# Scatter rounds beside ten groups of cells, and more of them beside the sort

## The chip, the cores and the metric

One NeuronCore of a Trainium2 chip runs the whole program. Its engines are TensorE (matrix products), VectorE, ScalarE, GpSimd and SyncE; each has its own instruction queue, and they wait for each other on semaphores. SyncE, ScalarE and GpSimd also issue DMA transfers. The metric is the device time of one execution in microseconds.

## What is computed

The reference is a graph network of four layers over 3125 nodes and 103125 edges. Each layer is followed by a residual addition and a layer norm. Cut to what matters here:

```python
def _L0_gnn_ref(H, row, col, num_nodes):
    norm = jnp.sqrt(jnp.sum(H * H, axis=1, keepdims=True))
    Hn = H / jnp.maximum(norm, EPS)
    scores = jnp.sum(Hn[row] * Hn[col], axis=1)
    ...
    attn = e / s[row]
    out = jax.ops.segment_sum(attn[:, None] * H[col], row, num_segments=num_nodes)
    return out
x = _layernorm(x + _L0_gnn_ref(x, src, dst, 3125), axis=-1)
x = _layernorm(x + _L1_gnn_ref(x, edge_index, edge_attr_32, ...), axis=-1)
x = _layernorm(x + _L2_gnn_ref(x, L2_gnn_W, edge_weight, src, dst, edge_type_8), axis=-1)
x = _layernorm(x + _L3_gnn_ref(x, edge_index, edge_weight1, ...), axis=-1)
```

The edges are first brought into the order of their destinations: the scatter described below writes each edge's attributes and scalars to its place in a table in memory, and layers 1 to 3 read the table.

## The kernel before, in words

**The stages.** The nodes form 25 tiles of 128. Layer 0 needs, for each pair of tiles (a "cell"), the exponentials of all cosines between the nodes of both, and how often each pair of nodes occurs as an edge. Up to about 600 us the kernel sorts the edges' keys by cells (VectorE, `sort_keys`, in 18 merge steps m; from m = 8 on, TensorE turns the keys twice in each step, line 878) and, beside that, computes all cosines (TensorE, L867) and their exponentials (ScalarE, L1079) in 125 chunks, which SyncE stores (L621). The chunks are spread over the turns of the keys by `CHUNKS_BESIDE`: nearly all turns of odd number have some, those of even number have none after the first.

**The cell stage.** Then 378 groups of four sorted tiles run through a pipeline (`cell_sweep`). Per group SyncE loads four blocks of exponentials (L651, into a ring of `EXPO_RING` = 8 slots), after it has read their addresses from a table into registers (L656, 32 addresses once per round of 8 groups). ScalarE makes the one-hots of the sources (L1099, L1105), VectorE those of the destinations (L1738), TensorE counts (L896, 4 products), VectorE weighs the counts with the exponentials (L1747), TensorE sums (L904, 8 passes of float32), VectorE adds (L1755). The loop's body holds `CELL_UNROLL` = 16 groups.

**The scatter rounds.** Beside all that, 54 rounds bring the edges into order. A round has three blocks j of five columns. VectorE ranks a round's edges in eight small instructions (`rank_step`, L1393 to L1413) and signals the positions. Loads bring the attributes into `attr_in` (three slots), 127 partitions from one part of the input and the last partition from another (`load_last`, in the first 17 rounds alone). ScalarE packs each block (`pack`, L1071 to L1073) into one of three slots of `row1`, once the loads are there and the scatter that last used the slot has landed. GpSimd issues 15 scatters per round, one per column (L552), as packs come.

**Where the rounds stand.** Twelve rounds (`EARLY`) stand in the sort: VectorE ranks them at m = 1, 5 and 8 to 17 (`RANK_BESIDE`), ScalarE packs two of them in the first turn and one behind the exponentials of each turn 1, 3, ... 19, and SyncE loads for the next one. ScalarE's queue is in order: a pack that waits holds the exponentials behind it, and TensorE's cosines wait for exponentials two chunks back. The other 42 rounds stand beside eight groups of cells each: VectorE ranks round r + `EARLY` in the groups of round r (one part of seven per group), ScalarE packs the one before it behind groups 1, 3 and 5 and loads the next behind groups 2, 4 and 6 (its own queue, L1118). SyncE waits at groups 1, 3 and 5 for the pack (L664, L665) and loads the last partition or signals that there is none.

Of the kernel before, what the change touches and what calls it, by code (L numbers as in the profile page):

```python
# [21 lines left out]
P = 128  # L22
# [3 lines left out]
G = 4  # L26
# [15 lines left out]
NSC = 3  # L42
# [35 lines left out]
CELL_ROUND = 8  # L78
CELL_UNROLL = 2 * CELL_ROUND
NC = NBLK // NSC * RANK_PARTS  # L80
RANK_BESIDE = (1, 5, *range(8, 18))
EARLY = len(RANK_BESIDE)
# [6 lines left out]
EXPO_RING = CELL_ROUND  # L89
CHUNKS_BESIDE = [24, 8, 0, 8, 0, 8, 0, 9, 0, 9, 0, 10, 0, 11, 0, 11, 0, 11, 0, 11, 0, 5, 0]  # L90
# [7 lines left out]
def gnn_kernel(nc, x, src, dst, attr, etype, ew, ew1, w1s, w1d, w1e, w2b, wi, wh, xw_w,  # L98
# [7 lines left out]
    with ctx:  # L106
# [324 lines left out]
        def cell_sweep(e, step, beside, rounds):  # L431
# [17 lines left out]
            for t in range(rounds // 2 * U, (rounds // 2 + 1) * U):  # L449
                peeled(t, True)  # L450
            assert rounds % 2 == 0 and rounds // 2 + 1 == NC // U - 1
            for t in range((NC // U - 1) * U, NC + 3):
                peeled(t, False)
# [129 lines left out]
        def _(sp):  # L583
# [27 lines left out]
            def load_attr(q, j):  # L611
                if q:
                    sp.wait_ge(s_pack, q * NSC + (j + 1 - NSC))
                cols = ds((q * NSC + j) * (CB * FE), CB * FE)
                sp.dma_start(attr_in[0:EP - 1, j, :], at_v[:, cols]).then_inc(s_at[j], 16)
                load_last(q, j)
# [14 lines left out]
            for turn in range(len(CHUNKS_BESIDE)):  # L631
# [6 lines left out]
                if turn == 0 or (turn % 2 == 1 and r < EARLY - 1):  # L638
                    r += 1
                    for j in range(NSC):  # L640
                        load_attr(r, j)
# [11 lines left out]

            def cell_round(r, attr, last, groups=CELL_ROUND):

                at_blocks = nc.values_load_multi_w_load_instructions(  # L656
                    code_blocks[0:1, ds(r * (CELL_ROUND * G), groups * G)], engines=[mybir.EngineType.SP], min_val=0,
                    max_val=(NT * NT - 1) * P * P * 4,
                    skip_runtime_bounds_check_because="the codes are clamped to the last block when they are written")[1]
                for c in range(groups):  # L660
                    load_expo(Group(r * CELL_ROUND + c, c, 0), c, at_blocks[c * G:(c + 1) * G])
                    if attr and c in (1, 3, 5):
                        q, j = r + EARLY - 1, c // 2
                        sp.wait_ge(s_pack, q * NSC + (j + 1 - NSC))  # L664
                        sp.nop(nofuse=True)  # L665
                        if last:
                            load_last(q, j)
                        else:
                            sp.sem_inc(s_last[j], 16)
            cell_round(0, False, False)  # L670
            with sp.Fori(1, LAST_ROUNDS - EARLY + 1) as q:
                cell_round(q, True, True)
            with sp.Fori(LAST_ROUNDS - EARLY + 1, CELL_ROUNDS + 1) as q:
                cell_round(q, True, False)
            with sp.Fori(CELL_ROUNDS + 1, NC // CELL_ROUND) as q:
                cell_round(q, False, False)
            cell_round(NC // CELL_ROUND, False, False, NC % CELL_ROUND)
# [368 lines left out]
        def _(act):  # L1046
# [13 lines left out]
            def pack(r, j):  # L1060
                act.wait_ge(s_at[j], r * 16 + 16)
                act.wait_ge(s_last[j], r * 16 + 16)
# [19 lines left out]
            for turn in range(len(CHUNKS_BESIDE)):  # L1082
# [6 lines left out]
                if turn == 0 or (turn % 2 == 1 and r < EARLY):  # L1089
# [31 lines left out]
            def beside(r, c):  # L1121
                if c in (1, 3, 5) and not (isinstance(r, int) and (r == 0 or r > CELL_ROUNDS)):
                    pack(r + EARLY - 1, c // 2)
                if c in (2, 4, 6) and not (isinstance(r, int) and r >= CELL_ROUNDS):
                    load_attr(r + EARLY, c // 2 - 1)
# [205 lines left out]
        def _(dve):  # L1331
# [193 lines left out]
            def sort_keys():  # L1525
# [119 lines left out]
                for m in range(1, 19):  # L1645
                    parts = 2 if m == 17 else KPARTS
                    end = parts * 4 * P
                    if m in RANK_BESIDE:
# [527 lines left out]
```

## Time and profile before

| | us |
|---|---|
| median of 3 runs | 6202.66 (6198.01 to 6204.29) |
| the profiled execution | 6203.27 |
| its span | 6201.5 |
| VectorE busy over the span | 4197.5 (68%) |
| TensorE busy | 4357.8 (70%) |
| GpSimd busy | 4184.4 (67%) |
| ScalarE busy | 2589.0 (42%) |

Busy time does not count the instructions by which a queue issues DMAs, waits or reads registers. SyncE has such instructions only: it never shows as busy, and has to be read from its queue, written SPq. In a row of the order of time, the bracket at the end tells how long the engine was idle before the instruction and what ended that. The chain is followed back from the last instruction: at each step to what released it, or to the instruction before it on its engine. PE is TensorE, DVE VectorE, ACT ScalarE, POOL GpSimd. The program's names for buffers that share memory are mixed in the rows: `big` holds the exponentials, `sort_a` the stage of cosines, `qT_all` the keys, `edges_by_destination` the table of edges.

### The profile page before, as it was taken

How to read it: one execution, taken by the hardware profiler on the slowest of the kernel's cores; microseconds unless marked ns; L12 is line 12 of the kernel's file. 1: busy time of each engine (PE TensorE's matmuls, PEld its weight loads, DVE VectorE, ACT ScalarE, POOL GpSimd, SP SyncE). 2: the span in 40 equal slices, each digit the busy share in tenths (PEclk: the TensorE clock that was granted, in tenths of full speed). 3: DMA queues.
4: the chain of work that ended last, by engine and by line, in shares of the span. 5: the costliest groups of instructions: out<-in, count | busy, mean ns of one | idle time of the engine just before them, and what ended most of it. 6: DMA issues, size and time to landing. Idle time of an engine off the chain costs nothing.

```text
span 6201.5 us, 153414 instructions
## 1 busy us (share of the span) xinstructions
PE 4357.8 (70%) x34827; PEld 3735.9 (60%) x34828; DVE 4197.5 (68%) x13075; ACT 2589.0 (42%) x8398; POOL 4184.4 (67%) x4299
## 2 busy tenths in 40 slices
PE   2544898889666666663333335888888888888887
PEld 2222888889556555543333334777777677777776
DVE  7998777777666666634434445777777767777776
ACT  0322787878333333331111112444444434444443
POOL 0553677774577777727777775777777757777774
PEclk9776555555555556555555555555555555555555
DMA  3433455544222222221111112111111311111113
GB/s 127 117 101 102 129 139 129 130 130 117 36 41 41 40 41 40 40 53 26 26 26 26 26 26 26 26 26 26 26 26 26 25 23 26 26 26 26 26 26 22
DMA packets 595918, 328.88 MB, mean 53 GB/s; under 512 B 222328, under 2 KB 529585, under 8 KB 595820
## 3 DMA queue, kind: packets, MB, share of 16 engines
q0 software_dynamic: 137024, 129.39, 12.2%
q1 hardware_dynamic: 442668, 188.07, 11.7%
q10 hardware_dynamic: 16128, 10.24, 0.6%
q8 instruction: 46, 0.75, 0.1%
q14 instruction: 52, 0.43, 0.0%
HBM read 245.12 MB, written 82.18 MB: 53 GB/s over the span
## 4 chain that ended last, share of the span: by engine, by line
PE 26%; POOL 26%; issue 22%; DVE 12%; DMA 8%; SPq 3%; ACT 1%; DVEq 1%; POOLq 0%; ACTq 0%
POOL xg L575 26%; PE PS L904 8%; DMA xg<-conv_nodes,gidx 7%; PE PS L793 5%; PE PS L784 3%; SPq L651 3%; DVE qT_all L1532 2%; DVE qT_all L1533 2%; PE PS L896 2%; PE PS L774 1%; PE PS L816 1%; PE PS L1007 1%; PE PS L802 1%; DMA xg<-relation_nodes,gidx 1%; DVE big L1497 1%
## 5 line engine op out<-in xcount | busy, mean ns | idle before, releaser
L575 POOL DMA_INDIRECT xg<-conv_nodes,gidx x1808 | 1709.2, 945 | 651.6 <-issue 463.6
L552 POOL DMA_INDIRECT edges_by_destination<-row,slot_i x810 | 874.0, 1079 | 608.6 <-ACT slot_i L1073 385.0
L575 POOL DMA_INDIRECT xg<-relation_nodes,gidx x832 | 785.0, 944 | 349.7 <-issue 246.5
L575 POOL DMA_INDIRECT xg<-source_part,gidx x832 | 808.7, 972 | 292.5 <-issue 252.6
L1837 DVE TENSOR_TENSOR OUT<-OUT,PS 128x65 f32 (+1 forms) x1664 | 369.8, 222 | 769.7 <-PE PS L1007 548.3
L793 PE MATMUL PS<-xg,sort_b 128*128 128x66 f32 x3616 | 879.3, 425 | 3.6 <-DVE sort_b L1919 3.6
L1007 PE MATMUL PS<-xg,sort_b 128*128 128x64 f32 x1664 | 408.5, 427 | 642.2 <-DMA xg<-relation_nodes,gidx 362.2
L793 PEld LDWEIGHTS PS<-xg,sort_b 128*128 128x128 f32 x3616 | 812.9, 330 | 43.6 <-issue 31.1
L1007 PEld LDWEIGHTS PS<-xg,sort_b 128*128 128x128 f32 x1664 | 370.4, 328 | 680.9 <-issue 638.0
L904 PE MATMUL PS<-qT_all,xg 128*128 x3024 | 729.4, 423 | 30.0 <-DVE xg L1747 25.5
L904 PEld LDWEIGHTS PS<-qT_all,xg 128*128 128x128 f32 x3024 | 688.4, 333 | 47.5 <-issue 47.1
L952 PE MATMUL PS<-node,sort_b 128*128 x2496 | 341.7, 230 | 374.8 <-ACT fT L1250 374.7
L952 PEld LDWEIGHTS PS<-node,sort_b 128*128 128x128 bf16 x2496 | 254.7, 108 | 437.0 <-issue 407.6
L1099 ACT ACTIVATE big<-iota_h,lo_s 128x128 bf16<-128x128 bf16 x1512 | 479.1, 387 | 28.7 <-DVEq L1732 25.4
L1865 DVE TENSOR_TENSOR sort_b<-PS,xg 128x264 f32<-128x264 f32 x452 | 195.5, 433 | 404.7 <-DMA xg<-conv_nodes,gidx 398.2
L784 PE MATMUL PS<-node,sort_b 128*128 x5424 | 447.3, 242 | 15.9 <-ACT sort_b L1176 1.8
L784 PEld LDWEIGHTS PS<-node,sort_b 128*128 128x128 bf16 x5424 | 351.5, 125 | 120.7 <-issue 95.2
L774 PE MATMUL PS<-ident_h,OH 128*128 128x128 bf16 x2640 | 392.8, 303 | 11.9 <-DVE OH L1827 11.9
L1176 ACT ACTIVATE sort_b<-PS 128x512 bf16<-128x512 bf16 x660 | 380.4, 576 | 17.8 <-PE PS L774 17.8
L1747 DVE TENSOR_TENSOR xg<-PS,big 128x512 f32<-128x512 f32 x378 | 258.9, 685 | 162.8 <-PE PS L896 100.2
L1919 DVE TENSOR_TENSOR sort_b<-OH,wgt 128x512 f32<-128x512 bf16 x452 | 313.4, 693 | 64.3 <-ACT wgt L1199 44.5
L1855 DVE CUSTOM_DVE_ANT_0 sort_b<-PS,sort_b,ref_old 128x512 f32<-128x512 f32 x452 | 338.4, 749 | 27.0 <-issue 15.6
(348 smaller groups left out, 8778.4 us busy)
## 6 DMA issues: line engine op xcount, KB each, us to landing
big<-edges_by_source SPq DMA_DIRECT2D x1512, 64.0 KB
edges_by_source<-sort_a SPq DMA_DIRECT2D x125, 320.0 KB, 2.9
xg<-conv_nodes,gidx POOLq DMA_INDIRECT x1808
edges_by_destination<-feat SPq DMA_DIRECT2D x1, 15688.0 KB, 44.6
rows<-edges_by_destination SPq DMA_DIRECT2D x208, 74.0 KB
xg<-source_part,gidx POOLq DMA_INDIRECT x832
xg<-relation_nodes,gidx POOLq DMA_INDIRECT x832
edges_by_destination<-row,slot_i POOLq DMA_INDIRECT x810
```

What stands on the lines that cost most here:

```text
L552: pool.indirect_dma_start(out=t_edge1[:, :], in_=row1[:, j, c * RF:(c + 1) * RF], in_offset=None, out_offset=bass.IndirectOffsetOnAxis(ap= ...
L575: pool.indirect_dma_start(out=xg[:, g.ring, j, cols], out_offset=None, in_=table[:, :], in_offset=bass.IndirectOffsetOnAxis(ap=gidx[:, g.r ...
L774: last = tr(bank_h(bank)[:, tile(j)], OH[:, g.ring, j, :], ident_h[:, :])
L784: last = mm(banks(0)[:, j * q.K:(j + 1) * q.K], OHT[:, g.ring, tile(j)], node3[:, ds(b * (3 * q.K) + part_ * q.K, q.K)], start=(part_ == 0 ...
L793: last = mm(banks(6 + g.par)[:, 0:NV], OHW[:, g.ring, tile(j)], xg[:, g.ring, j, VAL:XW_], start=(j == 0), stop=(j == G - 1))
L904: last = mm(banks(4 + g.par)[:, 0:NV], cellw[:, g.par, tile(j)], qT_all[:, ds(at_d[j], NV)], start=(j == 0), stop=(j == G - 1))
L952: mm(o, OHT[:, g.ring, tile(j)], node3[:, ds(b[j] * (3 * D) + part_ * D, D)], start=(part_ == 0), stop=False)
L1007: last = mm(banks(6 + g.par)[:, j * D:(j + 1) * D], OHW[:, g.ring, tile(j)], xg[:, g.ring, j, VAL:VAL + D], start=True, stop=True)
L1099: last = A(off_source[:, g.par, tile(j)], iota_h[:, :], ACT.Square, bias=lo_s[:, ds(g.k * G + j, 1)])
L1176: A(OHT[:, g.ring, :], bank_h(1)[:, 0:S], ACT.Copy).then_inc(q.ohT.sem, 1)
L1837: V.tensor_tensor(o, o, banks(6 + g.par)[:, j * width:(j + 1) * width], ALU.add).then_inc(q.acc.sem, 1)
L1855: V.tensor_tensor_reduce(out=sm, in0=banks(4 + g.par), in1=pen[:, g.par, :], scale=1.0, scalar=ref_old[:, pm], op0=ALU.add, op1=ALU.max, a ...
```

## The change

A round of cells has ten groups in place of eight, the loop's body 20, and the ring of exponentials ten slots. SyncE reads the addresses in two halves of five groups (20 each). Eighteen rounds stand in the sort in place of twelve: the ranks at m = 1 and 5, one each at m = 8 to 11, two at 12, one at 13, two at 14, one at 15, two at 16, one at 17 and three at 18; the packs in the first turn (two) and in the 16 turns of `ROUNDS_BESIDE`, of which 8, 12, 16, 20 and 22 have no exponentials. 36 rounds are left in the cell stage, with packs behind groups 1, 4 and 7 and loads behind 2, 5 and 8. All 17 rounds with a last partition now stand in the sort, so SyncE does not wait for packs in the cell stage any more and loads nothing but exponentials there, and packs of later rounds don't wait for `s_last`.

```diff
-CELL_ROUND = 8
+CELL_ROUND = 10
 CELL_UNROLL = 2 * CELL_ROUND
-NC = NBLK // NSC * RANK_PARTS
-RANK_BESIDE = (1, 5, *range(8, 18))
-EARLY = len(RANK_BESIDE)
+NC = 378
+ROUNDS_BESIDE = (1, 3, 5, 7, 8, 9, 11, 12, 13, 15, 16, 17, 19, 20, 21, 22)
+RANKS_BESIDE = {1: 1, 5: 1, **{m: sum(min(max(t // 2, 0), 10) == m - 8 for t in ROUNDS_BESIDE) for m in range(8, 19)}}
+EARLY = sum(RANKS_BESIDE.values())
...
+HALF_ROUND = -(-CELL_ROUND // 2)
...
-                load_last(q, j)
+                if q < LAST_ROUNDS:
+                    load_last(q, j)
...
-                if turn == 0 or (turn % 2 == 1 and r < EARLY - 1):
+                if turn == 0 or (turn in ROUNDS_BESIDE and r < EARLY - 1):
...
-            def cell_round(r, attr, last, groups=CELL_ROUND):
+            def cell_round(r, groups=CELL_ROUND):
+
+                def read_blocks(c0):
+                    n = min(HALF_ROUND, groups - c0)
+                    return nc.values_load_multi_w_load_instructions(
+                        code_blocks[0:1, ds(r * (CELL_ROUND * G) + c0 * G, n * G)], engines=[mybir.EngineType.SP], min_val=0,
...
                 for c in range(groups):
-                    load_expo(Group(r * CELL_ROUND + c, c, 0), c, at_blocks[c * G:(c + 1) * G])
-                    if attr and c in (1, 3, 5):
-                        q, j = r + EARLY - 1, c // 2
-                        sp.wait_ge(s_pack, q * NSC + (j + 1 - NSC))
-                        sp.nop(nofuse=True)
-                        if last:
-                            load_last(q, j)
-                        else:
-                            sp.sem_inc(s_last[j], 16)
...
+                    k = c % HALF_ROUND
+                    if k == 0:
+                        at_blocks = read_blocks(c)
+                    load_expo(Group(r * CELL_ROUND + c, c, 0), c, at_blocks[k * G:(k + 1) * G])
+            cell_round(0)
+            with sp.Fori(1, NC // CELL_ROUND) as q:
+                cell_round(q)
+            cell_round(NC // CELL_ROUND, NC % CELL_ROUND)
...
-                act.wait_ge(s_last[j], r * 16 + 16)
+                if isinstance(r, int) and r < LAST_ROUNDS:
+                    act.wait_ge(s_last[j], r * 16 + 16)
...
-                if turn == 0 or (turn % 2 == 1 and r < EARLY):
+                if turn == 0 or turn in ROUNDS_BESIDE:
...
-                if c in (1, 3, 5) and not (isinstance(r, int) and (r == 0 or r > CELL_ROUNDS)):
-                    pack(r + EARLY - 1, c // 2)
-                if c in (2, 4, 6) and not (isinstance(r, int) and r >= CELL_ROUNDS):
-                    load_attr(r + EARLY, c // 2 - 1)
+                if c in (1, 4, 7) and not (isinstance(r, int) and (r == 0 or r > CELL_ROUNDS)):
+                    pack(r + EARLY - 1, c // 3)
+                if c in (2, 5, 8) and not (isinstance(r, int) and r >= CELL_ROUNDS):
+                    load_attr(r + EARLY, c // 3)
...
-                    if m in RANK_BESIDE:
+                    for _ in range(RANKS_BESIDE.get(m, 0)):
                         rank_early(r)
                         r += 1
```

## Rows read from the trace of the kernel before

**Rows 1.** The page: chain that ended last, shares of the span by engine
```profile
PE 26%; POOL 26%; issue 22%; DVE 12%; DMA 8%; SPq 3%; ACT 1%; DVEq 1%; POOLq 0%; ACTq 0%
```

**Rows 2.** Stretches: stretch, its length, busy us of each engine (instructions), granted clock, DMA
```profile
310.00:465.00 155.00, 67.54 (x368) 42.31 (x369) 147.82 (x261) 35.08 (x78) 81.72 (x70) 0.71 0.34 101
1085.00:1240.00 155.00, 133.92 (x734) 130.52 (x734) 115.69 (x246) 124.29 (x378) 119.92 (x116) 0.50 0.50 129
```

**Rows 3.** Waits, 700 to 1480 us: who waited for whom, us in total, times, longest
```profile
POOL edges_by_destination L552 <- issue: 158.3, 519, 0.3
ACT row L1071 <- DMA edges_by_destination<-row,slot_i: 123.9, 39, 4.7
DVE xg L1747 <- PE PS L896: 95.5, 39, 3.9
```

**Rows 4.** Order of time, 939 to 965 us: start, us, instruction, [idle before <-releaser]
```profile
939.55 0.96 POOL L552 DMA_INDIRECT edges_by_destination<-row,slot_i  x1 [0.30 <-issue]
...
943.38 0.34 ACT L1071 ACTIVATE row<-attr_in 128x160 f32<-128x160 f32 x1 [4.34 <-DMA edges_by_destination<-row,slot_i]
...
950.91 1.92 PE L904 MATMUL PS<-qT_all,xg 128*128 x8
...
953.05 1.92 PE L904 MATMUL PS<-qT_all,xg 128*128 x8
...
964.25 0.34 ACT L1071 ACTIVATE row<-attr_in 128x160 f32<-128x160 f32 x1 [4.38 <-DMA edges_by_destination<-row,slot_i]
```

**Rows 5.** Chain, 0 to 3000 us: start, us, SyncE's reads of the addresses
```profile
600.82 2.07 SPq L656
...
742.57 1.90 SPq L656
...
817.58 1.87 SPq L656
```

**Rows 6.** Chain, 798 to 822 us: pieces of one SyncE round
```profile
802.81 0.03 SPq L459
...
804.80 0.05 SPq L664
...
804.97 0.04 SPq L459
...
817.14 0.03 SPq L673
```

**Rows 7.** Line 656, SyncE's read: count, ns min/median/max, first and last start
```profile
L656 SPq TENSOR_LOAD <-xT x48: 532/1874/2070, 600.8 to 1532.2; - x48
```

**Rows 8.** Order of time, VectorE: the cell stage's last addition
```profile
1547.57 0.22 DVE L1755 TENSOR_TENSOR OUT<-OUT,PS 128x66 f32 x1 [1.48 <-PE PS L904]
```

**Rows 9.** Order of time, VectorE: first instruction of a rank step, first behind it
```profile
226.44 0.57 DVE L1393 TENSOR_TENSOR sort_a<-sort_a,vrow 128x390 f32<-128x390 f32 x1
...
231.14 0.43 DVE L1627 COPY qT_all<-PS 128x256 f32<-128x256 f32 x1
```

**Rows 10.** Order of time, sort: GpSimd's first and last scatters
```profile
334.90 1.03 POOL L552 DMA_INDIRECT edges_by_destination<-row,slot_i  x1 [11.43 <-ACT slot_i L1073]
...
401.64 1.06 POOL L552 DMA_INDIRECT edges_by_destination<-row,slot_i  x1 [13.19 <-ACT slot_i L1073]
...
413.42 1.57 POOL L552 DMA_INDIRECT edges_by_destination<-row,slot_i  x1 [0.30 <-issue]
...
423.60 0.96 POOL L552 DMA_INDIRECT edges_by_destination<-row,slot_i  x1 [0.30 <-issue]
```

**Rows 11.** Order of time, ScalarE in the sort: first exponentials after a pack
```profile
354.70 0.70 ACT L1079 ACTIVATE sort_a<-PS 128x640 f32<-128x640 f32 x1 [19.66 <-PE PS L867]
...
569.71 0.70 ACT L1079 ACTIVATE sort_a<-PS 128x640 f32<-128x640 f32 x1 [18.13 <-PE PS L867]
```

**Rows 12.** Order of time, TensorE: a turn of the keys after cosines
```profile
366.81 2.82 PE L878 MATMUL PS<-ident,qT_all 128*128 128x128 f32 x12 [3.05 <-DVE qT_all L1536]
```

**Rows 13.** Line 1532, 188 to 600 us: the sort's exchanges, ns min/median/max
```profile
L1532 DVE TENSOR_TENSOR qT_all<-qT_all x165: 414/958/973, 189.7 to 580.7; 128x768 f32<-128x768 f32 x109, 128x256 f32<-128x256 f32 x43, 128x512 f32<-128x512 f32 x13
```

More of the change, by code:

```diff
@@ L448, in cell_sweep @@
             loop(1, rounds // 2, True)
-            for t in range(rounds // 2 * U, (rounds // 2 + 1) * U):
+            assert rounds % 2 == 0 and (rounds + 1) * CELL_ROUND <= NC
+            for t in range(rounds // 2 * U, NC + 3):
                 peeled(t, True)
-            assert rounds % 2 == 0 and rounds // 2 + 1 == NC // U - 1
-            for t in range((NC // U - 1) * U, NC + 3):
-                peeled(t, False)
         def wait_done(e, count, g, back=0):
@@ L652, in load_expo @@
                         .then_inc(s_expo[slot], 16)
-            def cell_round(r, attr, last, groups=CELL_ROUND):
[L656 to L659, printed above, removed]
-                for c in range(groups):
-                    load_expo(Group(r * CELL_ROUND + c, c, 0), c, at_blocks[c * G:(c + 1) * G])
-                    if attr and c in (1, 3, 5):
-                        q, j = r + EARLY - 1, c // 2
-                        sp.wait_ge(s_pack, q * NSC + (j + 1 - NSC))
-                        sp.nop(nofuse=True)
-                        if last:
-                            load_last(q, j)
-                        else:
-                            sp.sem_inc(s_last[j], 16)
@@ L670, in _ @@
[L670 to L677, printed above, removed]
+            def cell_round(r, groups=CELL_ROUND):
[3 more added lines that the diff above has]
+                        code_blocks[0:1, ds(r * (CELL_ROUND * G) + c0 * G, n * G)], engines=[mybir.EngineType.SP], min_val=0,
+                        max_val=(NT * NT - 1) * P * P * 4,
+                        skip_runtime_bounds_check_because="the codes are clamped to the last block when they are written")[1]
+                for c in range(groups):
+                    k = c % HALF_ROUND
+                    if k == 0:
+                        at_blocks = read_blocks(c)
+                    load_expo(Group(r * CELL_ROUND + c, c, 0), c, at_blocks[k * G:(k + 1) * G])
```

## The prediction, made before the changed kernel was run

> **What bounds the kernel now.** I read the table of stretches first, then the waits, then the order of time inside one round. The chain over the whole run [rows 1] is mostly gathers of the later passes, which the change does not touch. The stages it touches are the sort (about 155 to 600 us) and the cell stage (600.8 to 1547.8 us). In the sort VectorE is busy for 147.8 of 155 us, so it is the bound there and every operation added to it counts in full [rows 2]. In the cell stage no engine is full: TensorE 133.9, ScalarE 124.3, VectorE 115.7, GpSimd 119.9 of 155 us [rows 2].
>
> The waits say why [rows 3]. GpSimd's large idle item is "issue", 158.3 us over 519 scatters, 0.3 us behind each. ScalarE waits 39 times, 123.9 us in all (3.2 us each), for a scatter to land. VectorE then waits 39 times for TensorE. So once a round ScalarE, TensorE and VectorE stand behind the scatter queue. In time [rows 4]: ScalarE's pack at 943.38 waited 4.34 us, the next such pack is at 964.25, a round of 20.87 us for 8 groups. Between stalls TensorE's groups come at 2.14 us (950.91, 953.05), at a granted clock of 0.50, its level of 1.2 GHz. Eight of them are 17.1 us, the other 3.7 are the wait for GpSimd, whose 15 scatters need the 20.8 us.
>
> The next limit is SyncE, which issues four loads per group. From 742.57 to 817.58 it is on the chain and runs freely: four rounds in 75.01 us, 18.75 each, 2.34 per group [rows 5]. It is slower than TensorE's 2.14.
>
> **The change part by part.** I work against the profiled execution, 6203.27 us (span 6201.5); the median of the runs is 6202.66, 0.6 less.
>
> 1. Scatter queue against ten groups. Each loop round now has ten groups for the same 15 scatters. TensorE's ten groups are at least 21.4 us, over GpSimd's 20.8, and SyncE's (part 2) longer still. The packs stand three, three and four groups apart (6.4 us and more), near the 6.9 us that five scatters take, so the stall goes. ScalarE: 124.3 busy us in 155 are 16.7 per round of 20.8; two more groups at 1.9 make 20.5. VectorE: 15.5 and two more at 1.6, 18.7. What is late next is the SyncE queue.
>
> 2. SyncE's round. The pieces of a free round [rows 6]: from the start of one group to the next wait 1.99 (802.81 to 804.80), the wait and semaphore step for a pack 0.17, loop end to read 0.44 (817.14 to 817.58). Check: 8 x 1.99 + 3 x 0.17 + 0.44 + read 1.87 is 18.74, measured 18.75. The change drops the pack steps and reads 20 addresses twice in place of 32 once. A read takes 1.874 us for 32 and 0.532 for the 8 of the tail [rows 7]: 0.056 per address and 0.085 fixed, so 1.20 for 20. Ten groups: 19.9 + 0.44 + 2.40, 22.8 with a little for the second read's arithmetic; 2.28 per group. The 378 groups: 752 of groups, 91 of reads, 18 of loop ends, about 4 for slower reads at the start (2.07 at 600.8, [rows 5]) is 866 from first read to last load. No row shows this read of 20: the bounds are 850 (the second read free, groups at 1.96) and 890 (a read costs 1.87 at any size is 50 more, half of it taken since the row of 532 speaks against it). The last load then lands and is used: about 8 us (4.1 for a landing by [rows 4], a product, TensorE's 1.92 and one further group). Stage after: 874. Before: from the first read at 600.8 to the last addition's end, 1547.57 + 0.22 [rows 5, 8], 947.0. Gain **73 us**.
> Behind this the three early DMAs of one row and three pack waits per round are gone from the first five rounds too; they are in the 947, not in the 866.
>
> 3. Six more rank steps in the sort, one more at steps 12, 14 and 16 and three at step 18. One takes 226.44 to 231.14, 4.70 us [rows 9]. A first rank step covers TensorE's turn of the keys; the added ones cover nothing further, so 6 x 4.70 = **28.2 us** lost. In the cell stage the same work lay in the idle time of a VectorE busy 75%, so nothing is won there for removing it. Bounds 24 to 28.2.
>
> 4. Six more packs (ScalarE), 90 scatters (GpSimd) and 33 loads (SyncE's queue, 18 of them from ScalarE's) in the sort. They cost nothing on their own engines if they end before the next cosines. Queued behind a pack on ScalarE are the exponentials; TensorE's cosines wait for these, the turn of the keys stands behind the cosines, and VectorE waits for the turn. First pair: round 5's scatters begin at 334.90; a round of 15 took 22.9 (401.64 to 424.56) [rows 10]. The next pack's third block needs the last of them landed: a third block that ended at 939.25, 0.3 before the next scatter, released ScalarE by its landing at 943.38 [rows 4], 4.1 us. So ScalarE is free at 357 to 362. The exponentials that follow began at 354.70 after 19.66 idle [rows 11]; the added rank step moves them to 359.4. Behind them TensorE waited 3.05 us for VectorE [rows 12], which covers the rest: 0, at most 3. The later pairs, by the same walk with a round of 22.5 us, come out 4 (step 14), 6 (16) and 7 us (18) ahead: at step 18 scatters of the round before end about 588, the pack waits until 590.5, and the exponentials of 569.71 [rows 11] come at 597.9. SyncE's loads for a round (about 10 us of its queue) stand before the stores of the exponentials, and end at 362 in the first pair, inside a ring of three stores. The final pack ends near 636; the cells' addresses are ready at 628. SyncE starts at 629 regardless, its ring holds ten groups (23 us), so 8 us of ScalarE's lateness cost nothing once TensorE, at 2.14, catches up. Term: 0, bounds 0 to 12.
> Here the trace was weighed against a rule. The exchanges with two inputs from SBUF have a median of 958 ns over the whole sort beside the scatters [rows 13], where a scatter took up to 1.57 us against 0.96 elsewhere [rows 4, 10]: GpSimd gives way, and my 22.9 us hold that. The Trainium skill, SBUF — State Buffer, section on the shared port pair, says that such a VectorE operation and a GpSimd operation reading SBUF lock each other out for the whole instruction. By it the 90 scatters could also hold VectorE.
>
> Sum: 6203.3 - 73 + 28 = 6158, with 2 us of term 4: **6160 us**. Its own range, from the bounds, 6145 to 6192.
>
> **Rivals.**
> A. TensorE, not SyncE, sets the new pace: 378 x 2.14 = 809, 9 for the slower first group of each round, 12 at the ends, 830. That is 117 gained, 28 lost, **6115 us**. For it: in the round of [rows 4] TensorE sets the pace and nobody waits for SyncE. Against: the stalls had let SyncE draw a ring's length ahead; its free rounds are at 18.75 [rows 5].
> B. Slower: the doubled rounds stall the sort. Place: ScalarE's pack in steps 12, 14, 16 and 18. If a scatter round and its landing exceed the distance to the next exponentials by more than the spare time, VectorE stops at the turn. It decides from (73 - 28) / 6 = 7.5 us per added round beyond cover, thus from scatter rounds of about 33 us; uncovered whole, 6 x 22.9, it gives **6295 us**; at 11 us per round 6224. Against it: 22.9 is the longest shown here.
> C. The scatters hold VectorE as they are held. Priced from the rows, each of 90 would add up to the 0.6 us by which a scatter grew, 54: **6214 us**. Against it: the exchanges' longest is 973 ns though 11 rounds of scatters ran beside them [rows 13]. The rule's page is the one named in part 4.
> D. SyncE's read of 20 addresses costs as one of 32, 1.87: 19.9 + 0.44 + 3.74 = 24.1 per ten groups, 50 more in all, the stage 924: 23 gained, 28 lost, **6208 us**, no difference worth the name. Against it: the read of 8 took 0.532 [rows 7]. Half of it, 6185, is inside my own range.
>
> **How the numbers follow.** Forecast 0.74 (all of it between 6145 and 6192), A 0.12, B 0.06, C 0.03, D 0.05. The range takes in A and leaves out B, C and D: **6112 to 6192**. A measurement of this kernel can tell about 0.2% (12 us) from no change. Faster by more than that is below 6190: 0.73 of the forecast and A, 0.85. Within it: 0.01 of the forecast, D and 0.02 of C, 0.08. Slower, above 6215: B and the rest of C, 0.07.
>
> **What would show it.** Right: the read row twice per ten groups at 1.2 us; SyncE on the chain through the whole cell stage with rounds of 22.8; ScalarE's wait for landed scatters gone; VectorE's wait in the cell stage now for the loads; the cells' addresses ready 28 us later; last addition near 1502. Wrong: TensorE without gaps (A); VectorE waiting for TensorE between steps 12 and 18 (B); exchanges over 0.96 us (C); a read of 20 above 1.5 us (D); instruction fetches inside the longer loops, of which the trace of before has none visible in the steady cell stage.

## The result, and the profile after

The median fell from 6203.48 us (of four runs now) to **6154.70 us** (6150.72 to 6157.79): 0.9919 of the time before, 95% interval 0.9903 to 0.9934. The profiled execution took 6154.88 us with a span of 6153.1, against 6203.27 and 6201.5.

The page, chain that ended last, by engine and by line, answers to [rows 1]. TensorE has fallen from 26% to 17%; SyncE's queue has risen from 3% to 9%, almost all of it the issue of the cells' exponentials at line 652.

```profile
POOL 27%; issue 23%; PE 17%; DVE 12%; DMA 9%; SPq 9%; ACT 1%; DVEq 1%; POOLq 0%; ACTq 0%
POOL xg L575 26%; SPq L652 8%; DMA xg<-conv_nodes,gidx 7%; PE PS L787 5%; PE PS L778 3%; DVE qT_all L1527 2%; DVE qT_all L1528 2%; PE PS L1001 1%; PE PS L768 1%; PE PS L810 1%; PE PS L898 1%; SPq L659 1%; PE PS L796 1%; DMA big<-edges_by_source 1%; DMA xg<-relation_nodes,gidx 1%
```

The table of stretches answers to [rows 2]. In the cell stage (the second line) TensorE works 146.6 of 155 us where it worked 133.9, and GpSimd 107.4 where it worked 119.9. In the sort (the first) VectorE is still full, and GpSimd went from 81.7 to 113.5: the moved scatters.

```profile
310.00:465.00 155.00, 61.91 (x324) 37.58 (x330) 146.78 (x257) 36.55 (x93) 113.49 (x94) 0.70 0.36 105
1085.00:1240.00 155.00, 146.58 (x813) 144.32 (x810) 120.08 (x256) 134.00 (x404) 107.44 (x103) 0.50 0.54 138
```

The waits of 700 to 1430 us answer to [rows 3]. ScalarE's line for landed scatters, 123.9 us in 39 waits before, is no longer there. In its place GpSimd waits for ScalarE's packs, and VectorE waits for the loads of the exponentials.

```profile
POOL edges_by_destination L552 <- issue: 134.2, 419, 0.7
DVE xg L1742 <- DMA big<-edges_by_source: 105.4, 99, 3.2
POOL edges_by_destination L552 <- ACT slot_i L1068: 104.0, 58, 3.6
ACT OH L1100 <- PE PS L890: 90.0, 176, 2.2
```

SyncE's read (line 659; it answers to [rows 7]) runs 76 times at a median of 1.20 us:

```profile
L659 SPq TENSOR_LOAD <-xT x76: 754/1202/1404, 630.6 to 1495.5; - x76
```

and in the chain that ended last, from 1021 to 1025 us, SyncE's queue stands without a wait of its own, load after load up to the loop's end and the next read (the view leaves its shortest pieces out); this answers to [rows 6]:

```profile
1021.49 0.33 SPq L652
1021.91 0.38 SPq L652
1022.39 0.39 SPq L652
1022.87 0.39 SPq L652
1023.42 0.12 issue
1023.54 0.07 SPq L669
1023.66 1.20 SPq L659
```

Over the cell stage SyncE's queue holds the chain for 562 of 877 us, where it held it for 198 of 947; TensorE went from 614 to 98.

The order of time on VectorE has the last addition of the cells, 40 us earlier than [rows 8]:

```profile
1507.50 0.22 DVE L1750 TENSOR_TENSOR OUT<-OUT,PS 128x66 f32 x1 [1.48 <-PE PS L898]
```

Where the 48.4 us of span came from, with the cell stage counted from SyncE's first read to the end of the last addition:

```
                         before    after    difference
ahead of the cell stage   600.8    630.6      +29.8
cell stage                947.0    877.1      -69.9
behind it                4653.7   4645.4       -8.3
span                     6201.5   6153.1      -48.4
```

The last 8.3 us lie in code that the change does not touch; the section at the end returns to them.

### The profile page after: what moved, and what is told of

Same layout as the page of the kernel before. It is cut to its first block, busy times and chain, and to the rows that moved or that the text cites. A ratio compares the mean times of both kernels' runs of the same rounds, so it can differ in the third digit from the quotient of the medians.

```text
span 6153.1 us, 153041 instructions
## 1 busy us (share of the span) xinstructions
PE 4335.8 (70%) x34809; PEld 3724.4 (61%) x34828; DVE 4199.3 (68%) x13075; ACT 2583.7 (42%) x8398; POOL 4187.5 (68%) x4299
## 4 chain that ended last, share of the span: by engine, by line
POOL 27%; issue 23%; PE 17%; DVE 12%; DMA 9%; SPq 9%; ACT 1%; DVEq 1%; POOLq 0%; ACTq 0%
POOL xg L575 26%; SPq L652 8%; DMA xg<-conv_nodes,gidx 7%; PE PS L787 5%; PE PS L778 3%; DVE qT_all L1527 2%; DVE qT_all L1528 2%; PE PS L1001 1%; PE PS L768 1%; PE PS L810 1%; PE PS L898 1%; SPq L659 1%; PE PS L796 1%; DMA big<-edges_by_source 1%; DMA xg<-relation_nodes,gidx 1%
```

## The experiments

My theory: at eight groups the scatter queue is late last, and ten groups make SyncE's issuing late last; the moved rounds cost the sort six rank steps and nothing else. Rivals: the moving itself is what gains; TensorE, not SyncE, sets the new pace; the sort pays for the scatters too. The profiled execution of each kernel gave these pieces (us):

```
kernel                          start   cell stage   behind   median of its runs
before                          600.8     947.0      4653.7    6203.5
after                           630.6     877.1      4645.4    6154.7
eight groups, rounds moved      629.8     932.2      4653.2    6219.4
nine groups, rounds moved       630.0     884.5      4650.3    6164.9
three of four loads             629.3     821.7      4649.6    6104.4
addresses read twice            630.2     878.6      4674.6    6165.4
addresses read group by group   629.9     947.5      4673.2    6229.4
two rounds in SyncE's loop      629.5     878.5      4645.7    6154.8
double rounds early in sort     662.5     880.0      4651.8    6188.4
ScalarE loads 4 of 40           629.4     912.7      4644.7    6188.8
ScalarE loads 2 of 40           630.0     848.3      4644.2    6128.1
ScalarE loads 1, two rounds     629.9     877.0      4670.9    6160.5
ScalarE loads 2, read of 20     629.9     842.1      4643.2    6120.5
ScalarE loads 3, read of 20     630.0     907.2      4645.0    6184.2
```

**1. The moving alone.**

```diff
-CELL_ROUND = 10
+CELL_ROUND = 8
-                if c in (1, 4, 7) and ...: pack(r + EARLY - 1, c // 3)
-                if c in (2, 5, 8) and ...: load_attr(r + EARLY, c // 3)
+                if c in (1, 3, 5) and ...: pack(r + EARLY - 1, c // 2)
+                if c in (2, 4, 6) and ...: load_attr(r + EARLY, c // 2 - 1)
```

> The changed kernel with one number undone: eight groups of cells beside a scatter round again (packs behind groups 1, 3, 5 and loads behind 2, 4, 6), with the 18 rounds still moved into the sort. My theory: moving rounds alone buys nearly nothing, because it leaves 36 rounds of eight groups whose period is still set by the scatter queue (three scatters, some 17.4 us as before, 2.17 a group) and the 90 groups without rounds cost SyncE some 2.2 us each: 36 x 17.4 + 90 x 2.2 + 8 = 832 if the scatter queue still bounds, but SyncE's own pace of two half rounds of four reads and loads (4 x 1.99 + 0.44 + 1.0 a half is about 9.4, 18.8 to 20.8 the round by how far reads of 16 and loop end add up) gives 36 x 20.8 + 90 x 2.2 = 947 to 955. I expect the stage at 945 to 955 us and the whole at 6225 to 6245, slower than before by the added rank steps. Rival one, that moving the rounds out is what gains and ten groups do nothing: the same time as the changed kernel, about 6155. Rival two, the scatter queue was never late: the stage as before, 947, the whole 6230. A stage clearly under 900 would speak for the moving.

Measured: 6219.36 us, 1.0023 of before (1.0006 to 1.0039). (The 17.4 us that this text names as the period is wrong, [rows 4] has 20.87; the 945 to 955 were worked from that one.) The stage is 14.8 us shorter than before, and the start 29.0 later. So the moving by itself **loses 14 us**, and ten groups bring the other 55.1 (932.2 to 877.1). The first 288 groups, those beside rounds, were added up 733.5 us after the stage began, and in the kernel before 735.2: the pace beside a round did not change at all. The additions of the 288th group, in the order of time before and in this run:

```profile
1335.77 0.22 DVE L1755 TENSOR_TENSOR OUT<-OUT,PS 128x66 f32 x1 [0.82 <-PE PS L904]
```

```profile
1363.09 0.22 DVE L1750 TENSOR_TENSOR OUT<-OUT,PS 128x66 f32 x1 [0.85 <-PE PS L898]
```

It is the last 90 groups that are faster, here all free of rounds: 198.7 us, 2.21 each, for 211.8 before, when 48 of them stood beside rounds. The ring of exponentials follows the number of groups (`EXPO_RING = CELL_ROUND`), so this run has eight slots too and does not part the ring from the groups; that the scatters and not the ring set its pace is read from the waits. The waits of 700 to 1430 us show the same scatter wait as [rows 3]:

```profile
POOL edges_by_destination L552 <- issue: 142.4, 467, 0.3
ACT row L1066 <- DMA edges_by_destination<-row,slot_i: 125.4, 34, 4.7
```

**2. Nine groups.** `CELL_ROUND = 9`, all else as in the changed kernel.

> Nine groups of cells beside a round in place of ten, rounds moved as in the changed kernel. If SyncE's round is so many groups of 2.0 us and a fixed part for reads and loop ends, a round of nine costs about 20.9 us and the 54 groups that are left about 2.3 each: 36 x 20.9 + 54 x 2.3 + 8 = 885 us of stage, against 877 of the changed kernel, so the whole at 6158 to 6168. If the scatter queue of GpSimd still set the pace at nine, the stage would be that of three scatters a round (over 24 us, 36 x 24 + 54 x 2.3 = 988) and the whole about 6265. If TensorE set it, the stage would not move and the whole would be 6155.

Measured: 6164.91 us, 0.9918 (0.9896 to 0.9940), which the whole time cannot tell from the changed kernel's 0.9919; the stage is 884.5 where 885 was worked out, 7.4 longer. The wait for landed scatters is gone already at nine, but GpSimd has hardly room left, as the same view shows: it waits 19.4 us for packs, where ten groups left it 104.0.

```profile
POOL edges_by_destination L552 <- issue: 158.4, 500, 0.7
DVE xg L1742 <- DMA big<-edges_by_source: 93.1, 109, 3.4
POOL edges_by_destination L552 <- ACT slot_i L1068: 19.4, 15, 3.1
```

Not tried: nine groups with fewer rounds moved. Forty rounds of nine groups would fit as well (360 of 378), with 14 rounds in the sort in place of 18. By these rows that saves four rank steps of 4.78 us, 19 us, for 7.4 us more of stage. If nothing else stalled, it would be some 12 us faster than the changed kernel; this is an estimate, and it leaves out that SyncE would again load the last partition for three rounds.

**3. A quarter less for SyncE to issue.**

```diff
-                for j in range(G):
+                for j in range(G - 1):
                     sp.dma_start(expo_bytes[:, slot, j * 4 * P:(j + 1) * 4 * P], ...
-                    dve.wait_ge(s_expo[slot], uses * (16 * G) + 16 * G)
+                    dve.wait_ge(s_expo[slot], uses * (16 * (G - 1)) + 16 * (G - 1))
```

> The changed kernel with SyncE issuing three of the four loads of exponentials of a group; left out is the fourth block of 128 of each group's weights, so that part of the work isn't fetched. If SyncE's issuing of loads sets the pace of the cells, a group costs it about 0.48 us less, 378 x 0.48 = 181, and the next bound shows before that is used up: TensorE at some 2.15 us a group, a stage of 825 to 840 us and the whole at 6105 to 6118. If TensorE or ScalarE sets the pace already, the time stays at 6150 to 6158.

Measured: 6104.35 us, 0.9828 (0.9798 to 0.9857). The stage fell by 55.4 us to 821.7, with rounds of 21.40, and the stretch shows that TensorE has no gap left:

```profile
1085.00:1240.00 155.00, 155.00 (x872) 155.00 (x871) 130.33 (x273) 142.37 (x427) 113.32 (x110) 0.50 0.45 117
```

So SyncE was late last, and TensorE is next, 55 us behind, at its level of 1.2 GHz (granted 0.50). This run also moves a quarter fewer bytes of exponentials, so alone it does not part issuing from transfer; experiments 4 and 9 do, where the reads change and no transfer does.

**4. SyncE made slower.** First each half round's addresses were read twice:

```diff
                     if k == 0:
+                        read_blocks(c)
                         at_blocks = read_blocks(c)
```

> The changed kernel with SyncE reading each half round's 20 addresses twice in a row before the loads. 76 reads of 1.20 us are added to SyncE and to no other engine. If SyncE is what is late last, all of them show but those of which another engine hides a little: 36 to 40 us of the 91 if TensorE's slack were half, and the full 85 to 91 if SyncE never waits; SyncE's own waits in the stage are few, so I expect 80 to 92 more, the whole at 6235 to 6246. If SyncE has slack behind TensorE or the scatter queue, the time stays within 10 us of 6155.

Measured: 6165.43 us, 0.9916 (0.9894 to 0.9939), nothing of the 80 to 92 us. But line 659 ran 76 times, as in the changed kernel: the reads whose results nobody used had been dropped in the build.

```profile
L659 SPq TENSOR_LOAD <-xT x76: 753/1202/1404, 630.2 to 1496.8; - x76
```

It says nothing on SyncE. It is the changed kernel a second time, and the two ratios, 0.9916 and 0.9919, tell how well a ratio repeats. The two medians, 6165.4 and 6154.7, are 11 us apart, so smaller differences between whole times are read from the stages alone. Then the addresses were read for each group by itself, so that all reads are used:

```diff
-                    if k == 0:
-                        at_blocks = read_blocks(c)
-                    load_expo(..., at_blocks[k * G:(k + 1) * G])
+                    load_expo(..., read_blocks(c))
```

> Nothing left out: SyncE reads the addresses of each group by itself, four at a time, in place of 20 at a time, so that no read is dead and dropped. By the fixed and the per-address part of a read (0.085 and 0.056 us) a read of 4 takes 0.31 us: 378 x 0.31 = 117 against 76 x 1.20 = 91 us. If SyncE is late last all through the cell stage, 26 us more, and a little for the address arithmetic of each group: the stage at 900 to 915, the whole at 6176 to 6195. If SyncE has slack, no difference (within 5 us of 6155). If a read costs nearly the same at any size, as the rival with 1.87 us had it, 378 x 1 us and over would be added, above 6400.

Measured: 6229.37 us, 1.0045 (1.0029 to 1.0061); the stage 947.5, 70 more, where I had 23 to 38. The read itself was right, 0.299 us for 0.31:

```profile
L659 SPq TENSOR_LOAD <-xT x378: 295/299/508, 629.9 to 1570.0; - x189
```

From one read to the next it is 2.42 us inside a round, against 1.99 for a group without a read: 0.30 of the 0.43 is the read, 0.13 the arithmetic around it. 378 x 0.43 less the 91 us of the long reads is 71. The bytes and the loads are the same. Nearly every microsecond given to SyncE comes out in the time, so it has no slack.

**5. A longer loop body for SyncE.**

```diff
-            with sp.Fori(1, NC // CELL_ROUND) as q:
-                cell_round(q)
+            with sp.Fori(0, NC // CELL_ROUND // 2) as q:
+                cell_round(q * 2 + 1)
+                cell_round(q * 2 + 2)
```

> Nothing left out: the changed kernel with two rounds in SyncE's loop body, 18 loop ends fewer of 0.44 us. If SyncE is late last, 8 us less, 6145 to 6149; if it isn't, 6150 to 6158; if the longer body is fetched anew in the loop, above that.

Measured: 6154.81 us, 0.9917 (0.9902 to 0.9933), no gain. The chain of waits at the end of the doubled body, from the end of the last load to the next read:

```profile
1022.60 0.04 issue
1022.68 0.04 issue
1022.72 0.04 SPq L669
1022.76 0.21 issue
1022.98 0.08 SPq L669
1023.06 0.04 issue
1023.16 1.20 SPq L659
```

That is 0.57 us, where the single body has 0.40 (1022.87 + 0.39 to 1023.66 in the chain of the changed kernel), and the seam inside the doubled body, which has no branch, still takes 0.17. Two rounds thus pay 0.74 in place of 0.80, 1 us in the whole stage. The estimate had forgotten the part that stays, and the branch of the longer body is dearer; why, these runs don't tell.

**6. Four loads of forty to ScalarE.**

```diff
-                for c in range(groups):
+                for c in range(min(groups, CELL_ROUND - 1)):          # SyncE
             def beside(r, c):                                         # ScalarE
+                if c == 3 and not (isinstance(r, int) and r >= NC // CELL_ROUND):
+                    load_expo(r, CELL_ROUND - 1)
```

> Nothing left out: ScalarE issues the four loads of the tenth group of each round, behind the round's group 3, and SyncE those of the other nine. SyncE's round is then 22.9 - 2.0 = 20.9 us for ten groups, under TensorE's 21.5 (with three loads a group TensorE ran without gaps at 155.00 of 155 us, and the stage took 821.8). If SyncE is what is late last in the changed kernel, the stage falls from 877 to 830 to 840 us and the whole to 6110 to 6120. Rival: the issuing on ScalarE, 134 of 155 us busy there, costs it four issues of 0.4 us and a read of some 0.4 us per ten groups, 2 of 22.9 us, and ScalarE becomes late itself: 24.9 us a round at worst if it hits the chain in full, 75 us more than the changed kernel, 6230.

Measured: 6188.84 us, 0.9973 (0.9959 to 0.9987): slower than the changed kernel by 34. The stage is 912.7. The rival was right in kind, and there is a second cost that neither had. SyncE's reads come at two alternating round lengths, 22.8 and 25.4 us. The 22.8 I put down to ScalarE's own work with four issues in it, above SyncE's 20.9: from 700 to 1430 us ScalarE sat idle for 95.0 us of issue before line 1094, the largest of its idle items, and SyncE waited 79.2 us for free slots. The other 2.6 come once in 20 groups, at ScalarE's loop end. The page's list of DMA queues names what it is: instruction fetches.

```profile
q14 instruction: 132, 1.08, 0.1%
```

The changed kernel has 52 such packets. ScalarE's loop body of 20 groups grew from 315 instructions in the trace to 338, and is now fetched anew every time round: from its branch to the next instruction it is 2.4 us and more, where the changed kernel has 0.25.

**7. Two loads of forty to ScalarE**, taken from the same group: SyncE issues its blocks 0 and 1, ScalarE 2 and 3 (and reads only those two addresses; SyncE's second read has 18 in place of 20).

> Nothing left out: ScalarE issues two of the four loads of each round's tenth group, SyncE the other 38. From the run in which ScalarE issued all four and became the bound: there its round was some 24 us, of which read and issues took 2.7 (a read of 0.50, four issues at 0.475, the wait). With two loads it is about 1.6 on a round of 20.1 without waits, 21.7; SyncE's 22.9 less two times 0.475 and two addresses is 21.8; TensorE's is 21.4. If the pace is the longest of the three the stage is 822 + 36 x 0.4 to 0.9, 840 to 855, and the whole 6117 to 6135. Rival: three engines this near each other hold each other up, and the place behind group 3 costs ScalarE's work ahead of TensorE whatever its mean: the round stays at 22.9 or more, the whole at 6150 or above.

Measured: **6128.14 us**, 0.9876 (0.9856 to 0.9896), the stage 848.3. The same bytes are moved, in the stretch at 143 GB/s for 138. ScalarE's loads go over its own DMA queue, so this run alone does not part SyncE's issuing from its transfers; with experiment 4 it does, where SyncE only read more and the stage grew by 70 us. What held the cells in the changed kernel was the issuing. The loop body of ScalarE has 330 instructions and is not fetched. SyncE is still without a wait, at 22.13 us where I had 21.8. The difference is its reads: the median between 1.21 and 1.41.

```profile
L660 SPq TENSOR_LOAD <-xT x76: 754/1324/1478, 630.0 to 1466.0; - x76
```

The first read of a round, of 20 addresses, took 1.21 us, the second, of 18, took 1.41.

**8. One load of forty to ScalarE, and two rounds in SyncE's loop.** Experiments 7 and 5 together, with one load in place of two (the second read has 19 addresses).

> Nothing left out: ScalarE issues one load of forty, and SyncE's loop holds two rounds in place of one. SyncE: 22.9 less 0.475 and an address, less half a loop end (0.22), 22.1 to 22.2; ScalarE 20.1 and about 1.1, 21.2. The stage at 850 to 856, the whole at 6127 to 6135. If longer SyncE code has to be fetched inside the loop, or ScalarE's step holds TensorE up, the whole stays at 6150 or above.

Measured: 6160.46 us, 0.9926 (0.9909 to 0.9944), the stage 877.0, SyncE's round 22.93: no gain over the changed kernel. A load less saved 0.475 us a round, and the read of 19 took 1.64 in place of 1.20, 0.44 more.

```profile
L660 SPq TENSOR_LOAD <-xT x76: 763/1329/1706, 629.9 to 1494.5; - x76
```

**9. The length of the read.** Experiment 7 with SyncE reading all 20 addresses, then the same with three loads on ScalarE.

```diff
-  code_blocks[0:1, ds(..., n * G - (ACT_LOADS if c0 + n == CELL_ROUND else 0))]
+  code_blocks[0:1, ds(..., n * G)]
```

> Nothing left out: as the version in which ScalarE issues two loads of forty, but SyncE reads all 20 addresses of the second half round, the two that it doesn't use with them. The earlier runs had reads of 4, 8, 16, 20 and 32 addresses at 0.30, 0.53, 0.98, 1.20 and 1.87 us, and reads of 18 and 19 at 1.41 and 1.64: what is over a multiple of four seems to cost 0.22 us each, four together 0.22. By that the longer read is the shorter one, 1.20 for 1.41; SyncE had no idle in that version (22.14 us a round), so its round falls to 21.93 and the whole by 36 x 0.2 = 7 us, 6119 to 6123. If the length isn't the cause (but two engines that read at the same time, say), the read stays at 1.41 us and the whole at 6128.

> Nothing left out: as the last, with three of the forty loads on ScalarE. SyncE's round would be 21.46, TensorE's 21.4, ScalarE's 20.1 and some 2.1 to 2.3, 22.2 to 22.4: ScalarE becomes the one that is late last, the whole 6125 to 6140, worse than with two. If ScalarE had more room than that, TensorE's pace shows: the stage near 830 and the whole at 6105 to 6112.

With two loads: **6120.49 us**, 0.9864 (0.9845 to 0.9883), the fastest kernel here that leaves nothing out, 34 us under the changed one. Against experiment 7 the whole, 6128.1 to 6120.5, is within what the two ratios leave open, but the stage is 6.2 us shorter (848.3 to 842.1), where 7 were expected. ScalarE reads its two addresses at each round in both, so two engines that read do not make the read of 18 slow. The two reads that aren't used make the instruction shorter:

```profile
L660 SPq TENSOR_LOAD <-xT x76: 753/1197/1403, 629.9 to 1459.5; - x76
```

SyncE's round is 21.94, and TensorE has 1.9 us of idle left in 155:

```profile
1085.00:1240.00 155.00, 153.11 (x849) 151.06 (x847) 127.23 (x269) 139.83 (x417) 111.20 (x107) 0.50 0.56 144
```

With three loads: 6184.17 us, 0.9969 (0.9956 to 0.9983), far above the 6125 to 6140 that I expected. Four instructions more, 334 in place of 330, and ScalarE's loop is fetched again at every turn. SyncE's rounds are 22.7 and 25.3 us in turn; the shorter ones too are above the 22.2 to 22.4 of the text, and why stays open. Its order of time at the loop end, and the list of queues:

```profile
1017.25 0.63 ACT L1101 ACTIVATE OH<-big 128x512 bf16<-128x512 bf16 x1
1020.30 1.28 ACT L1095 ACTIVATE big<-iota_h,lo_s 128x128 bf16<-128x128 bf16 x4 [2.42 <-issue]
```

```profile
q14 instruction: 132, 1.08, 0.1%
```

From the branch to the next instruction it is 2.7 us here (2.5 to 3.5 over the loop's turns), in the version with two loads 0.26, whose list has:

```profile
q14 instruction: 52, 0.43, 0.0%
```

**10. The double rounds early in the sort.**

```diff
-ROUNDS_BESIDE = (1, 3, 5, 7, 8, 9, 11, 12, 13, 15, 16, 17, 19, 20, 21, 22)
+ROUNDS_BESIDE = (1, 2, 3, 4, 5, 6, 7, 8, 9, 10, 11, 13, 15, 17, 19, 21)
```

> Nothing left out: the double scatter rounds stand in steps 9 to 13 of the sort in place of the later ones, where a step of the sort is shorter than two scatter rounds. Theory: there the pack that waits for the first of the two rounds ends after the next exponentials are wanted; a step is some 31 to 40 us there and two rounds with their landing 22.9 x 2 = 46 us, so 5 to 12 us are missing at each of five steps, less the 3 us that cover it: the sort 25 to 45 us longer, the whole 6180 to 6200, with VectorE idle for TensorE in the sort and ScalarE's pack waits longer than 10.7 us. Rival: the buffers and the order leave enough room wherever the rounds are put, and only the rank steps count, six wherever they stand: the same 6155 within 5 us.

Measured: 6188.35 us, 0.9978 (0.9962 to 0.9994), as the theory had it. The cell stage is the same (880.0) and begins 31.9 us later. VectorE's order of time has the whole of it in four stalls, 33.4 us, where the text had five; each is behind TensorE's turn of the keys:

```profile
329.62 0.42 DVE L1622 COPY qT_all<-PS 128x256 f32<-128x256 f32 x1 [4.86 <-PE PS L872]
...
375.03 0.42 DVE L1622 COPY qT_all<-PS 128x256 f32<-128x256 f32 x1 [10.51 <-PE PS L872]
...
419.23 0.42 DVE L1622 COPY qT_all<-PS 128x256 f32<-128x256 f32 x1 [7.44 <-PE PS L872]
...
463.94 0.42 DVE L1622 COPY qT_all<-PS 128x256 f32<-128x256 f32 x1 [10.56 <-PE PS L872]
```

ScalarE's side, at the second of them: the pack's third block waits for a landed scatter until 360.88, and only then come the exponentials on which the cosines wait.

```profile
360.88 0.34 ACT L1066 ACTIVATE row<-attr_in 128x160 f32<-128x160 f32 x1 [6.65 <-DMA edges_by_destination<-row,slot_i]
...
361.35 1.28 ACT L1074 ACTIVATE sort_a<-PS 128x640 f32<-128x640 f32 x2
```

The mechanism of rival B is real; it is where the rounds stand in the changed kernel that keeps it away.

## Why the prediction was right, and where not

The time was 6154.7 for a forecast of 6160. The mechanism came as forecast; that the number is as near as 5 us is in part luck, as errors of both signs cancel (step 5). Step by step:

1. **The scatter stall goes, SyncE is late next: right.** ScalarE's line is gone from the waits; experiments 3, 4 and 7 show SyncE. Experiment 1 shows that the moving alone gains nothing; it is what lets ten groups stand beside each of the 36 rounds that are left. That SyncE would stand on the chain through the whole stage was too strong: it holds 562 of 877 us.
2. **SyncE's round: right, 0.13 us short.** The read of 20 took 1.20 as worked out from the reads of 32 and 8 (rival D is out). From first read to last load it was 871 us for 866: the rounds are 22.93 in the middle for 22.8, and the first four 23.2 to 24.2. The tail was 6 us for 8. The stage was 877.1 for 874, the gain 69.9 for 73. The loop end of 0.44 and the group of 1.99 were as worked out.
3. **Six rank steps, 28.2 us: right, a little low.** One right behind another takes 4.78 us and not 4.70, as VectorE's order of time at step 18 shows, which makes 28.7; the stage began 29.8 later (28.5 to 29.8 in the runs with the same sort). With the stage 3 us longer the last addition came at 1507.7, and not near 1502.

```profile
559.52 0.57 DVE L1388 TENSOR_TENSOR sort_a<-sort_a,vrow 128x390 f32<-128x390 f32 x1
...
564.31 0.56 DVE L1388 TENSOR_TENSOR sort_a<-sort_a,vrow 128x390 f32<-128x390 f32 x1 [0.21 <-DVE pos L1408]
...
569.09 0.60 DVE L1388 TENSOR_TENSOR sort_a<-sort_a,vrow 128x390 f32<-128x390 f32 x1 [0.21 <-DVE pos L1408]
```

4. **Packs and scatters in the sort at nothing: right.** The first pair left ScalarE free at 360.9, inside my 357 to 362, and the final pack ended at 637.4 for 636. VectorE's waits for TensorE's turns in the sort are the three that the kernel before has too, 1.6 us and twice 0.6. The two lines of ScalarE's order of time:

```profile
360.70 0.19 ACT L1068 ACTIVATE slot_i<-pos 128x5 int32<-128x5 f32 x1
...
637.23 0.19 ACT L1068 ACTIVATE slot_i<-pos 128x5 int32<-128x5 f32 x1
```

The 2 us that I put on it were not spent.

5. **That the rest stays as it is: wrong by 8.3 us.** The sum took everything behind the cells as fixed, without a row for it. The steps alone, -69.9 and +29.8, give 6163.2. The forecast had -73, +28 and +2, which is 6160; without the 8.3 us elsewhere it would have stood 3 us too low, with them it stood 5 too high.

The range of 6145 to 6192 is narrower than its bounds give when all are taken at once. A stage of 858 with 24 and nothing is 6138, one of 898 with 28.2 and 12 is 6195; the measured time lies inside either.

**The rivals.** A, TensorE as the new pace, 6115: not in the changed kernel, but its price was sound; with a quarter fewer loads TensorE had no gap, the stage took 821.7 for 830, and the whole 6104. B, stalls in the sort: absent, and shown real in experiment 10, at 4.9 to 10.6 us for a pair; it decides by the place of the round and not, as I had put it, only by a scatter round's length. C, scatters holding VectorE, is out: beside a third more scatters up to the last exchange (234 for 173) the exchanges have a median of 957 ns for the 958 of [rows 13].

```profile
L1527 DVE TENSOR_TENSOR qT_all<-qT_all x165: 414/957/994, 190.1 to 610.5; 128x768 f32<-128x768 f32 x109, 128x256 f32<-128x256 f32 x43, 128x512 f32<-128x512 f32 x13
```

By the rule of the Trainium skill (SBUF — State Buffer, section SBUF: two separate sides) a VectorE operation with two inputs from SBUF and a GpSimd operation that reads SBUF lock each other out for whole instructions. If the scatters are such operations, which no run here tells, VectorE would be held. The trace doesn't show it on VectorE's side; its longest exchange, 994 ns for 973 before, is all that could be put down to it.

## What to carry to other kernels

When a stall for a slow queue is spread over more work, look which engine issues the next thing, and add up its instructions one by one: here that sum, from four rows, gave the new pace within 1%. Then give some of the issuing to an engine with room, but watch that engine's loop body and the length of its register reads, since both can cost more than the issues saved. Work that is moved beside another stage is free only where its waits end before the next thing queued behind them is wanted; the place decides, and the same rounds put earlier cost 32 us.

## What was not expected of the hardware

**Reads of registers go by fours.** SyncE's reads of 4, 8, 16, 20 and 32 addresses took 0.30, 0.53, 0.98, 1.20 and 1.87 us, but 18 took 1.41 and 19 took 1.64: each one over a multiple of four costs about as much as a whole four. A read of 20 with two unused results is 0.21 us shorter than the read of 18, and the cell stage 6.2 us shorter (848.3 to 842.1). The Trainium skill (Runtime: NRT & Kernel Launch, section Instruction fetch mechanics) puts a register's load, for those from device memory at the start of a program, at about 200 ns even in bulk. These reads come from SBUF; the trace has nearly that for the odd ones, 0.22 us, and 0.056 us each where four go together.

**A loop body can outgrow what is held of it.** ScalarE's loop ran without fetches with 315, 326 and 330 instructions in its body and was fetched at each turn with 334 and 338, for 2.4 us and more from branch to next instruction in place of 0.26. The Trainium skill (Runtime: NRT & Kernel Launch, section Instruction fetch mechanics) has the mechanism: an engine holds two blocks of 256 instructions, and a branch back to what lies outside them waits for a fetch. The stall at the branch agrees with it. By that rule it is not the length alone that decides, since 334 instructions lie in two blocks or in three by where the loop begins. Each of these changes moved the beginning as well: in the trace 742, 750 and 754 instructions of ScalarE stand ahead of the loop where it was not fetched, 758 and 762 where it was. So the runs do not part length from place, and 334 is not shown to be a limit. The prediction had named such fetches as what would make it wrong; with 315 instructions they stayed away.

**The stretch behind the first pass has several lengths.** From the last gather of the first pass to the first one for the relations no instruction differs between the kernels, but it took 97.5 us before and 90.0 after, and 116.5 in the execution of experiment 4, the same program as after. The tables of stretches, in this order, show the granted clock: 0.64, 0.78 and 0.53.

```profile
2649.70:2747.20 97.50, 72.50 (x318) 56.04 (x316) 39.66 (x96) 38.22 (x73) 0.98 (x2) 0.64 0.24 69
```

```profile
2606.20:2696.20 90.00, 55.48 (x318) 39.74 (x316) 39.65 (x96) 37.70 (x73) 0.99 (x2) 0.78 0.27 75
```

```profile
2606.20:2722.70 116.50, 91.29 (x318) 62.44 (x316) 39.63 (x96) 38.21 (x72) 0.94 (x1) 0.53 0.20 58
```

TensorE runs the same 318 products in 72.5, 55.5 and 91.3 us, while VectorE's and ScalarE's busy time stays the same within 0.6 us. That is 7.5 of the 8.3 us above, and most of what separates the parts behind the cells in the table (4643 to 4675 us). So for a change of some tens of microseconds the profiles are compared stage by stage, and the whole by many runs. What decides which length an execution gets was not tried.
